# Shifting the second layer's experts by one group, and norm, Q, K and V by one unit, in a four-layer conditioned transformer

## What was changed

In units 5 to 8 (`late`) the experts' input is made in group 2 instead of 1, the first products run in groups 3 to 6 instead of 2 to 5, and the second ones in 4 to 7 instead of 3 to 6. In these units only the moments of norm 1 of unit u+3 stay at the end. The rest of it opens the following unit (6 to 9, `tail`), which counts the unit as u+2: normalisation first and the transposed input in group 0, Q and K in group 1, V in group 2 (it was in group 0). The per-head normalisation of Q and K of layer 2 is spread in group 4 instead of 2. The scores of the next unit are laid out over the groups in another way in units 7 and 8, and on the DMA queue the rows of the skew matrix stand behind the maxima instead of ahead of them. No arithmetic is added or taken away. The orders `d_order` and `LN_ORDER` and the ScalarE list follow in the same way and are left out here.

```diff
@@ -77,14 +77,16 @@
     def scores_at(u, g, i):
 
 
-        counts = (0, 2, 1, 2, 1, 1, 1, 0) if mlp_end(u) > 3 else (0, 1, 2, 2, 1, 1, 1, 0)
+        counts = (0, 1, 2, 2, 1, 1, 1, 0)
+        if late(u):
+            counts = (0, 2, 1, 2, 1, 1, 1, 0) if u + 1 < 2 * B else (0, 1, 1, 2, 2, 1, 1, 0)
         n, first = counts[g], sum(counts[:g])
         done = ((0, 0, 0, 0), (0, 0, 0, 1), (0, 1, 1, 2))[n]
         return range(2 * (first + done[i]), 2 * (first + done[i + 1]))
 
     ODD_AT = {4: (0, 4), 7: (4, 8)}
     GATED_AT = 2, 6
-    SPREAD_AT = 2
+    SPREAD_AT = 4
     VALUES_AT = {2: 0, 4: 1, 6: 2}
     DIVIDE_AT = {5: 0}
     OG, OW = 2, 16
@@ -100,19 +102,27 @@
 
     def mlp_at(u, g):
 
-        E = EXPERTS[u // B]
-        return range(g - 2, g - 1) if 0 <= g - 2 < E else (), range(g - 3, g - 2) if 0 <= g - 3 < E else ()
-
-    def mlp_end(u):
-
-        return 2 + EXPERTS[(u - 1) // B] if u >= 1 else 0
-
-    def norm_at(u):
-
-
-        return (3, 5) if mlp_end(u) < 4 else (7, 8)
-
-    NORMALISE_AT = 4
+        E, k = EXPERTS[u // B], g - mlp_input_at(u) - 1
+        return range(k, k + 1) if 0 <= k < E else (), range(k - 1, k) if 0 <= k - 1 < E else ()
+
+    def mlp_input_at(u):
+
+        return 2 if EXPERTS[u // B] > 1 else 1
+
+    def late(u):
+
+        return u >= 1 and EXPERTS[(u - 1) // B] > 1
+
+    def early(u):
+
+        return u + 3 < NU and not late(u)
+
+    def tail(u):
+
+        return late(u - 1) and u + 2 < NU
+
+    MOMENTS_AT, NORMALISE_AT, INPUT_AT = 3, 4, 5
+    QK_AT, V_AT = 1, 2
 
 
     V_JOBS = [("pt",)] + [("wt", k) for k in range(8)] + [("vv", k) for k in range(4)]
...
@@ -620,13 +629,13 @@
                 if u == 1:
                     sp.wait_ge(v_out, 16)
                     sp.wait_ge(up_zero, 1)
-                if u >= 1:
-                    for r in range(9 * u - 9, min(9 * u, DR - 1)):
-                        skew_row(r)
                 for c in {0: (4, 5), 1: (6, 7), 2: (8,)}.get(u, ()):
                     load_short(c)
                 if u + 1 < NU:
                     load_maxima(u + 1)
+                if u >= 1:
+                    for r in range(9 * u - 9, min(9 * u, DR - 1)):
+                        skew_row(r)
                 if u == 0:
                     used(sp, ("vv", 3))
                     sp.dma_start(vscr, vs[:, :]).then_inc(v_out, 16)
@@ -796,8 +805,10 @@
                     if u < NU:
                         for name in rotation_jobs(u, g)[1]:
                             rotation(name)
-                    if u + 3 < NU and g == norm_at(u)[0]:
+                    if early(u) and g == MOMENTS_AT:
                         deviation(LN_ORDER.index((1, u + 3)))
+                if late(u) and u + 3 < NU:
+                    deviation(LN_ORDER.index((1, u + 3)))
 
 
         @block.scalar
...
@@ -1451,14 +1464,17 @@
                         rotate(b)
                 if u >= 1:
                     used(dve, ("proj", u - 1))
+                    if tail(u):
+                        normalise(ln_no(1, u + 2), (u + 2) % B)
                     moments((u - 1) % B)
-                    normalise(ln_no(2, u - 1), (u - 1) % B)
-                if 2 * B <= u + 2 < NU:
-                    variances(u + 2)
+                    if not tail(u):
+                        normalise(ln_no(2, u - 1), (u - 1) % B)
                 for g in range(H // 2):
+                    if tail(u) and g == V_AT:
+                        variances(u + 2)
                     if g == 2 and u >= 1 and (u - 1) // B != 1:
                         cut_mlp_input(u - 1)
-                    if g == H // 2 - 1 and u + 3 < NU and norm_at(u)[1] < g:
+                    if g == H // 2 - 1 and early(u):
                         cut_input(u + 3)
                     for i in range(3):
                         if u + 1 < NU:
@@ -1466,10 +1482,12 @@
                                 maxima(u + 1, h)
                             if i == 0 and g in ODD_AT:
                                 odd_maxima(u + 1, *ODD_AT[g])
-                        if g == 1 and i == 1 and 2 * B <= u + 2 < NU:
+                        if g == V_AT + 1 and i == 1 and tail(u):
                             inverse_deviations(u + 2)
-                        if i == 0 and u + 3 < NU and norm_at(u)[1] < H // 2 and g == NORMALISE_AT:
+                        if i == 0 and early(u) and g == NORMALISE_AT:
                             normalise(ln_no(1, u + 3), (u + 3) % B)
+                        if i == 0 and tail(u) and g == 1:
+                            normalise(ln_no(2, u - 1), (u - 1) % B)
                         if i == 0 and u < NU:
                             for name in rotation_jobs(u, g)[0]:
                                 if name in V_JOBS:
@@ -1479,14 +1497,16 @@
                         if i == 1 and u >= 1:
                             for e in mlp_at(u - 1, g)[1]:
                                 mixture(u - 1, e)
-                    if g == SPREAD_AT and 2 * B <= u + 2 < NU:
+                    if tail(u) and g == QK_AT:
+                        cut_input(u + 2)
+                    if g == SPREAD_AT and tail(u):
                         second_parts(u + 2)
                     if (u, g) in CUT_AT:
                         cut_weights(CUT_AT[u, g])
                     if g == 2 and u == B:
                         dve.wait_ge(w_in[2], W_IN[2])
                         centre(Wqkv[:, 2, 0:2 * C], gm)
-                    if g == 1 and u >= 1 and (u - 1) // B == 1:
+                    if late(u) and g == mlp_input_at(u - 1):
                         cut_mlp_input(u - 1)
                         mlp_gates(u - 1)
                     if g in DIVIDE_AT and u < NU:
@@ -1497,19 +1517,15 @@
                                 skew_vectors(name)
                             else:
                                 rotation(name)
-                    if u + 3 < NU and g == norm_at(u)[0]:
+                    if early(u) and g == MOMENTS_AT:
                         norm_1(u + 3)
                 if u < NU:
                     divide(u, OG - 1)
-                if u + 3 < NU and norm_at(u)[1] == H // 2:
-                    normalise(ln_no(1, u + 3), (u + 3) % B)
-                if u < NU and norm_at(u)[1] == H // 2:
-                    residual(u)
-                if u + 3 < NU and norm_at(u)[1] == H // 2:
-                    cut_input(u + 3)
-                if u + 3 < 2 * B:
+                if late(u) and u + 3 < NU:
+                    norm_1(u + 3)
+                if early(u):
                     second_parts(u + 3)
-                if u < NU and norm_at(u)[1] < H // 2:
+                if u < NU:
                     residual(u)
             rotate(B - 1)
 
@@ -1905,7 +1921,7 @@
                 for g in range(H // 2):
                     if u < NU:
                         weights(u, g)
-                    if g == 0 and u + 2 < NU:
+                    if g == (V_AT if tail(u) else 0) and u + 2 < NU:
                         v_of(u + 2)
                     for i in range(3):
                         if u + 1 < NU:
@@ -1922,7 +1938,7 @@
                                 rotation(name)
                     if g == SPREAD_AT and 2 * B <= u + 2 < NU:
                         deviations(u + 2)
-                    if g == 1 and u >= 1:
+                    if u >= 1 and g == mlp_input_at(u - 1):
                         mlp_input(u - 1)
                     if g in VALUES_AT and u < NU:
                         values(u, VALUES_AT[g])
@@ -1931,17 +1947,17 @@
                             rotation(name)
                     if g == H // 2 - 1 and u + 1 < NU:
                         maxima(u + 1)
-                    if u + 3 < NU and g == norm_at(u)[1]:
+                    if early(u) and g == INPUT_AT:
                         input_transposed(u + 3)
+                    if tail(u) and g == 0:
+                        input_transposed(u + 2)
+                    if tail(u) and g == QK_AT:
+                        qk_of(u + 2)
                 if u < NU:
                     values(u, HG - 1)
-                if u < NU and norm_at(u)[1] == H // 2:
-                    projection(u)
-                if u + 3 < NU and norm_at(u)[1] == H // 2:
-                    input_transposed(u + 3)
-                if u + 3 < NU:
+                if early(u):
                     qk_of(u + 3)
-                if u < NU and norm_at(u)[1] < H // 2:
+                if u < NU:
                     projection(u)
             rotate(B - 1)
...
```

More of the change, by code:

```diff
@@ L177, in cond_sequence_kernel @@
                 d_order += [("nm", u + 1)]
-            if u + 3 < NU and g == norm_at(u)[1]:
+            if early(u) and g == INPUT_AT:
                 d_order += [("t1", u + 3)]
-        if u < NU and norm_at(u)[1] == H // 2:
-            d_order += [("proj", u)]
-        if u + 3 < NU and norm_at(u)[1] == H // 2:
-            d_order += [("t1", u + 3)]
-        if u + 3 < NU:
+            if tail(u):
```

(17 more changed lines are left out.)

## The program it belongs to

```python
x: (4, 256, 144)                       # 16 heads of 9
for L in (0, 1, 2):
    sh1, sc1, g1, sh2, sc2, g2 = split(silu(cond) @ W_ada[L] + b_ada[L], 6)
    h = ln(x) * (1 + sc1) + sh1
    q, k, v = heads(h @ W_qkv[L] + b_qkv[L])
    if L == 2:
        q, k = ln(q) * g_q, ln(k) * g_k            # over the 9 of a head
    x = x + g1 * (softmax(q @ k.T / 3) @ v @ W_proj[L] + b_proj[L])
    h = ln(x) * (1 + sc2) + sh2
    if L == 1:                         # 4 experts of width 576, the top 2 weighted
        cw = softmax over the top 2 of (h @ w_gate), 0 elsewhere
        x = x + g2 * sum_e cw[e] * (gelu(h @ w1[e] + b1[e]) @ w2[e] + b2[e])
    else:
        x = x + g2 * (gelu(h @ W1[L] + b1[L]) @ W2[L] + b2[L])
R = expm(skew(silu(cond) @ W.T + b))   # 64 x 64, one per batch
U = qr(P).Q                            # 144 x 64
out = x + (x @ U @ R - x @ U) @ U.T
```

## Baseline

| | before |
|---|---|
| median of three runs | 718.87 us (718.76 to 722.0) |
| the profiled execution, own time | 720.3 us |
| its span | 718.6 us |
| TensorE busy | 517.5 us (72%) |
| VectorE busy | 458.8 us (64%) |
| ScalarE busy | 319.1 us (44%) |
| GpSimd busy | 272.2 us (38%) |
| mean granted clock of TensorE | 0.74 of full speed |
| chain that ended last | TensorE 45%, VectorE 23%, issue 16%, GpSimd 9%, ScalarE 4% |

### Profiler output for the unedited kernel

The page is one execution under the profiler, slowest core; times in us unless marked ns, Lnnn a source line. Parts: engine busy times, 40 slices in busy tenths (PEclk is TensorE's granted clock), DMA queues, the critical chain, the costliest instruction groups (busy, mean ns, idle before and its releaser), DMA issues.

```text
span 718.6 us, 11122 instructions
## 1 busy us (share of the span) xinstructions
PE 517.5 (72%) x3506; PEld 314.4 (44%) x3506; DVE 458.8 (64%) x1413; ACT 319.1 (44%) x454; POOL 272.2 (38%) x654
## 2 busy tenths in 40 slices
PE   2594779664735747559858967976996768987866
PEld 2360321432413424236635744653673446565544
DVE  7415495878888877775566575666767576464431
ACT  0212422452633626437746826945682742533402
POOL 6100133657555666554433542552345331010100
PEclk9965555675866757768987967986896785686966
DMA  7235121620200202001000200110020011000000
GB/s 201 92 102 151 38 57 25 185 69 24 75 14 9 68 1 62 15 26 51 1 1 1 68 8 0 28 49 1 1 75 2 0 43 34 1 2 0 2 25 8
DMA packets 47451, 29.04 MB, mean 40 GB/s; under 512 B 6004, under 2 KB 45462, under 8 KB 47268
## 3 DMA queue, kind: packets, MB, share of 16 engines
q1 hardware_dynamic: 47394, 28.34, 13.8%
HBM read 22.28 MB, written 5.94 MB: 39 GB/s over the span
## 4 chain that ended last, share of the span: by engine, by line
PE 45%; DVE 23%; issue 16%; POOL 9%; ACT 4%; SPq 1%; DMA 1%; POOLq 0%; DVEq 0%; ACTq 0%
PE A L1848 10%; PE D L1871 7%; PE O L1694 3%; DVE nm L1147 3%; PE D L1655 3%; PE A L1853 2%; DVE sc L1157 2%; DVE xh L1081 2%; PE D L1781 2%; DVE vb L1349 2%; PE D L1883 2%; DVE Pt L1213 2%; PE D L1607 2%; DVE cut L1034 2%; PE A L1680 1%
## 5 line engine op out<-in xcount | busy, mean ns | idle before, releaser
L945 ACT ACTIVATE PT<-A 128x1024 f32<-128x1024 f32 x96 | 98.1, 1022 | 90.3 <-PE A L1680 90.0
L1848 PE MATMUL A<-h2T,W 128*128 128x256 f32 (+1 forms) x240 | 96.2, 496 | 1.6 <-ACT h2F L916 1.2
L875 ACT CAST sc<-D 128x512 bf16<-128x512 f32 x96 | 55.7, 584 | 77.7 <-PE D L1655 77.6
L1655 PE MATMUL D<-KS,QS 54*128 54x256 bf16 x384 | 45.6, 320 | 55.3 <-DVE nm L1147 49.7
L751 POOL TENSOR_SCALAR qsc<-vb 64x1 f32<-64x1 f32 x64 | 19.3, 302 | 171.9 <-DVE vb L1349 171.9
L1147 DVE TENSOR_REDUCE nm<-D 128x2 bf16<-128x512 f32 x96 | 66.3, 691 | 26.6 <-PE D L1655 25.8
L1694 PE MATMUL O<-PT,V 128*32 128x256 f32 x768 | 68.9, 482 | 7.0 <-DVE ob L1178 5.8
L705 POOL TENSOR_TENSOR rstd<-ve,mhalf 128x2 f32<-128x2 f32 x24 | 16.7, 697 | 130.8 <-DVE ve L1073 130.8
L1848 PEld LDWEIGHTS A<-h2T,W 128*128 128x128 f32 (+1 forms) x240 | 44.7, 234 | 26.2 <-issue 22.1
L1655 PEld LDWEIGHTS D<-KS,QS 54*128 54x128 bf16 x384 | 14.5, 100 | 82.8 <-issue 51.7
L905 ACT ACTIVATE G<-A 128x1024 f32<-128x1024 f32 (+1 forms) x48 | 33.6, 701 | 34.3 <-PE A L1853 33.4
(11 more groups left out here) (268 smaller groups left out, 1102.5 us busy)
## 6 DMA issues: line engine op xcount, KB each, us to landing
parts_scratch<-parts SPq DMA_DIRECT2D x36, 144.0 KB
QS<-parts_scratch SPq DMA_DIRECT2D x144, 36.0 KB
KS<-parts_scratch SPq DMA_DIRECT2D x144, 36.0 KB
W<-in_L_cond_w_dram SPq DMA_DIRECT2D x10, 288.0 KB
gates<-gates_scratch SPq DMA_DIRECT2D x3, 576.0 KB, 5.6
W<-in_L_cond_W_dram SPq DMA_DIRECT2D x1, 1134.0 KB
WF<-in_L_cond_w_dram SPq DMA_DIRECT2D x5, 216.0 KB
x<-in_x_dram SPq DMA_DIRECT2D x4, 144.0 KB, 2.6
```

The costliest lines, as they stand in the source:

```text
L875: release(nc.scalar.copy(sc[:, h // 2, :, :], D(name)[:, :].rearrange("p (n k) -> p n k", n=NT)), name)
L945: release(nc.scalar.activation(PT[:, n % NPT, :, :], A(name)[:, :, :], ACT.Exp, scale=SCALE), name)
L1655: last = mm(d[e][:, k * T:(k + 1) * T], QS[i][rows, h // 2, k * P:(k + 1) * P], KS[i][rows, h // 2, :], start=True, stop=True)
L1848: mm(o, W1[L][:, e, c * P:c * P + rows], h2T[:, :], start=True, stop=False)
```

## On the chip

The edit cost 0.66% of the run time.

The changed kernel took 722.99 us (median), the kernel before 718.93 us: a ratio of 1.0066 (95% interval 1.0041 to 1.0092). It is slower, where 709 us were forecast. A second measurement, on the chip of the last experiments, gave 722.23 beside 719.9 us, 1.0029 (1.0002 to 1.0056).

What follows compares the result with a forecast made beforehand. It took TensorE's in-order stream to bound units 5 to 9, except at joints. Of 6.6 us at each of four joints, 26 us at most, over half is given back: net about 10 us, so 709 us, 8 in 10 between 698 and 722.

Steps and rivals of the forecast that it cites:

- counter-case: Joints of units: Q and K ready two groups later, stacks end at 608, maxima and next weights wait 5 us; slower 0.16.
- 6.5 us in a unit of 52: Units 5 to 9: TensorE busy 45.5 of 52 us, so only 6.5 us of idle time can be won.
- the last reduction: At the joint: transposed maxima wait 2.6 us each for VectorE's last reduction; the last expert's second product can fill it.
- hF: At the joint: Q and K products wait 1.2 us for ScalarE's hF; standing behind weights and scores covers it.
- the cast of scores: Transposition ahead of the experts waits 2.8 us for a cast of scores; V now separates scores from experts' input.
- 26 us at most: Upper limit of the gain: 6.6 us at each of four joints.
- over half given back: Transposition behind residual and a normalisation, experts one group later behind the same gates: more than half the gain is lost.
- the store: Third part of Q and K, unit 9: store at 585.2 us becomes ready two groups of about 5 us later.
- the net of 10 us: Whole kernel: gain of about 10 us left from at most 26 us after more than half is given back.
- 732 us: Kernel time if maxima wait 5 us in all four units and the fill fails too.

## Review

### Why the prediction was wrong

The prediction said 709 us, 10 less than before, and named as its strongest counter-case that the maxima (the row maxima of the scores, which the next unit's first products, its weights, need) would wait on the DMA queue behind the stacked parts of Q and K. The kernel got 4.1 us slower (722.99 against 718.93), and the counter-case is what happened.

**The main cause: two loads stand too late in SyncE's DMA queue.** Q and K of a coming unit are stacked by 24 small transfers, 8.7 to 9 us of issuing, on the same queue as the load of the next unit's maxima and ahead of it. After the change these stacks end 3.5 to 5.6 us after the maxima are ready, so the first matmuls of units 7 to 10 wait for them, 11.3 us in all; and the last rows of the skew matrix, behind both, hold unit 8 for another 4.6 us. With the maxima on ScalarE's queue and these rows issued one unit earlier, everything else as changed, the kernel took 708.51 us beside 720.57 for the kernel before: the late loads together are worth about 14 us of the 722 to 723. With only the per-head normalisation one group earlier it took 710.13 us, one group later 749.22.

**How the loss reads in the traces: half of it or more is busy time at a lower clock.** The 14 us are not simply the 11.3 and the 4.6. From the residual of unit 4 to that of unit 11 TensorE stood idle for 70.7 us before the change and for 68.4 and 67.5 us in two profiles of the changed kernel, and its matmuls took 296.8 us before and 302.9 and 303.5 after, at a granted clock of 0.80 before and 0.77 and 0.78 after. With the maxima alone moved to ScalarE's queue (714.37 us) it was idle for 67.9 us, no less than with the waits, since other waits took their place; the matmuls took 294.3 us at 0.81. With both loads out of the way it was idle for 60.7 us and the matmuls took 295.2. Part of this difference in clock cannot come from the waits: in unit 6, ahead of the first of them, the matmuls took 48.4 us at 0.82 in both profiles of the changed kernel and 46.7 at 0.86 with the maxima alone moved. How much of it the waits cause is open.

**What bounds the stretch: right, with two readings off.** It said that TensorE's stream bounds units 5 to 9 and that only its idle time at the joints can be won, 6.5 us in a unit of 52. Without the two DMA waits its idle time in units 5 to 11 is 60.7 us, before the change 70.7. But the 52 us are a window laid across units 6 and 7 and not a unit: units 6 to 8 took 59.6 to 64.8 us, with TensorE idle for 11.8 to 12.3. And the time of the work did not stay as it was: the same matmuls took 6.1 us more after the change.

**The gains: right in kind, and in size with some luck.** It said that the waits for the last reduction, for hF and for the cast of scores would go at four joints (a joint is where one unit ends and the next begins), 26 us at most, over half given back. There were 21.5 us of them: the cast was waited for at three joints only, and the last reduction at the fourth joint for 1.2 us and not 2.6. They went (8.9 to 0, 4.6 to 0.2, 8.0 to 0 us), and new ones came (for hS 4.5 instead of 2.5, for h2F 5.8 instead of 4.4, for the reduction ahead of the gates 2.5). Two waits in the rotation of unit 9, which it did not name, shrank as well (for Vq 5.8 to 3.5, for a reduction 4.6 to 0.6), while a third grew from 0.3 to 2.3. Net, with the DMA waits out of the way, the order is worth 12 us, where 10 were forecast.

**The step that failed: the wait behind the stacks was worked out and then put at nothing in the sum.** It said that the store would slip by two groups of about 5 us, so that in unit 9 the stacks would end 5 us too late for the maxima; but this went into a counter-case, slower being given 16%, and the net of 10 us has no term for it. It came at all four joints. Counted from the opening of the unit, the store slipped by 10.3, 10.7, 15.2 and 9.8 us in units 6 to 9; the load of the maxima had stood 6.1, 6.1, 7.1 and 5.0 us behind the end of the stacks before the change; and after it the stacks ended 4.8, 5.1, 3.5 and 5.6 us after the maxima were ready. At the joint of units 6 and 7 the queue before the change was, with the skew rows, already full:

```profile
409.12 4.38 SPq L582 DMA_DIRECT2D KS<-parts_scratch  x12
413.54 5.40 SPq L616 DMA_DIRECT2D Up<-skew_scratch  x9
419.65 1.33 SPq L590 DMA_DIRECT2D QS<-nmT  x2
```

Stacks and skew rows ended 0.7 us ahead of the maxima's load. It cost nothing, because of what TensorE did then:

```profile
422.75 2.26 PE L1883 MATMUL D<-Wpg,oT 128*128 128x144 f32 x8 [1.87 <-issue]
...
431.97 0.39 PE L1680 MATMUL A<-QS,KS 55*128 55x256 bf16 x4
```

The weights, which need the maxima, came 12.3 us after the issue of the load, because transposition, Q and K stood between. The change takes exactly this work out of the joint, so the weights follow the projection at once, and moves the load later. Slack was taken from both ends, and the net counted neither: it priced the work between the projection and the weights only as exposed waits, not as cover for a transfer.

**The size of the counter-case: too large a wait, too small a chance.** It put 5 us at each of four joints; 3.4, 3.4, 1.7 and 2.8 us came. Its 732 us also let a part of the gains fail, and they did not fail; how the 732 is added up does not follow from its terms. The right sign was in reach: four waits of 5 us on top of 709 are 729 us.

**Missed altogether: the skew rows.** The change puts them behind the maxima. As they stood ahead, 5.4 us in length, the maxima of units 7 and 8 would have come later still; that was not run, only read from the length of the block. Behind them they make the first step of the rotation in unit 8 wait, since it needs them at the start of that unit. Moving only the last nine of them one unit forward gave 715.05 us, beside 720.57 for the kernel before.

**Open.** That last move was worth 6.7 us by the ratios to the kernel before (1.0029 and 0.9936, with room for 2 to 11), and its wait only 4.6. Part of the rest may be clock, in a profile that is the fastest of ten executions. Unit 9 in the changed kernel, then with the rows moved, then with only the maxima on ScalarE's queue:

```profile
554.00:610.80 56.80, 45.48 (x319) 28.49 (x319) 35.20 (x95) 24.68 (x37) 16.09 (x36) 0.65 0.08 22
```

```profile
542.00:595.80 53.80, 42.29 (x319) 27.23 (x319) 35.10 (x95) 24.69 (x37) 15.90 (x35) 0.72 0.09 25
```

```profile
546.50:599.80 53.30, 42.06 (x322) 27.14 (x323) 34.96 (x94) 24.79 (x37) 16.81 (x36) 0.72 0.09 25
```

Nearly the same matmuls take 45.5 us at a granted clock of 0.65 (45.5 again in the second profile) and 42.3 and 42.1 at 0.72. The full level, 1, is 2.4 GHz and 0.5 is 1.2 GHz, and in all three kernels unit 9 opens at 0.5. It is tempting to blame the long stop in unit 8, but the third kernel stops there for 8.2 us, longer than the 4.6 of the changed one, and still has 0.72. What lowers the clock in the changed kernel stays open.

### What to carry to other kernels

Work that fills the gap between a transfer's issue and its use is cover, even where it looks like a chain of exposed waits: before taking it out, read for every load whose use comes earlier how long it takes to issue and land, and what stands ahead of it on its queue. A queue with an in-order list is an engine like the others: when a producer moves by a group, write down for each joint, not for one, when its transfers end and which urgent load stands behind them. A short, urgent load belongs on another queue than a train of many small ones, or the train goes early enough. And a wait's length in a trace is not what its removal is worth: taking out 11.3 us of waits left TensorE's idle time as it was, and the kernel still became some 7 us faster by the ratios to the kernel before (1.0029 and 0.9927).

### What the runs showed of the hardware

Issuing many small transfers takes long on the queue that issues them: 24 stacks of 36 KB took 0.36 us each to issue, 9 skew rows of 0.1 KB about 0.6 us each, and two loads of the maxima 0.67 us each. The Trainium skill, page "DMA: Bandwidth & Descriptors", section "Issuing engines are not separate DMA queues", says that starting transfers from several engines saves only the sequencer's time for issuing, "which is usually small relative to the DMA itself". Here that time was the larger part: in the chain that ended last in the changed kernel SyncE's issuing has 7% and the transfers 3%, nine skew rows took 5.39 us to issue and the last landed 1.71 us after its issue began, and with only the maxima loaded from ScalarE's queue the kernel went from 1.0029 to 0.9927 of the kernel before (722.2 and 714.4 us).

No loss from ScalarE's issuing showed: the two loads took 1.3 to 1.9 us of its time at a joint, and at that of units 7 and 8 it then sat idle until TensorE's next weights released it, 4.5 us after its copy of the maxima.
